# A four-layer graph network on one core: nine matrix frames to seven row frames in the loop, and a shorter ScalarE frame

## The chip, the cores and the metric

The kernel runs on one core of a Trainium2 chip. TensorE (PE) multiplies matrices, VectorE (DVE) and ScalarE (ACT) work on tiles in SBUF and read the matrix products out of PSUM, GpSimd (POOL) issues the gathers, and SyncE (SP) issues most other transfers. The engines run side by side and meet only at semaphores. The metric is the device time of the one launch in microseconds; lower is better.

## The reference

There are 3125 nodes with 64 features and 103125 edges, sorted by destination. Four layers follow one another, each added to its input and normalised by node:

```
edge_index = stack([src, dst])
x = layernorm(x + L0(x))   # per edge: x[src] @ weight[type], 16 types, summed by dst
x = layernorm(x + L1(x))   # mean of x[src] by dst, then concat([agg, x]) @ W.T + b
x = layernorm(x + L2(x))   # sum of x[src] * edge_weight by dst
x = layernorm(x + L3(x))   # four such weighted sums in a row, |differences|, @ fc_w.T + bias, prelu
```

A sum over edges is the same for every feature, so it is a product with a 3125 x 3125 matrix. Layer 1 needs the matrix of edge counts, layers 2 and 3 the matrix of edge weights (five products). Layer 0 depends on the edge's type and is summed edge by edge.

## The kernel before

**Edges, tiles and frames.** The sorted edges are cut into 806 tiles of 128. Four tiles (`G`) make a frame, so there are 202 frames (`NF`). Seven frames (`KF`), 28 tiles, make a block; there are 29 blocks (`NB`), the last of six frames. Each frame has two jobs that do not depend on each other.

**The matrix frame** adds the frame's edges to both matrices. VectorE makes the one-hot selectors: `sel_f` by source (L1100) and four `key_b` (L1103). ScalarE multiplies the keys by the edge weights into `key_w` (L827, four instructions) and casts the source selector to bf16 (L831). TensorE multiplies selectors by keys, four matmuls for the weights and four for the counts (L1578, with its sums in one of two pairs of PSUM banks). Then VectorE adds the first node's column to `stage` (L1080) and copies the counts of the second place (L1081), and ScalarE copies the rest out (L820, L821) in `put_out`. `stage` is a ring of two blocks of 125 columns. When a block of columns is complete, SyncE stores it to memory (L591).

**The row frame** is layer 0. GpSimd gathers the 128 rows of each tile, already multiplied by their type's weights, from `rel_rows` in memory (L726, four gathers for a frame, into one of two halves of `gathered`, one half for each block). VectorE makes the selector by destination (L1116 in the loop, L1111 after it), and TensorE sums the rows (L1589, sixteen matmuls). GpSimd may gather frame k of block b once row frame k of block b-2 has been summed (the wait on `rel_done` in `gather`), that is, at most fourteen row frames ahead. At the end of a block come a few instructions that turn its sums into `acc` (L1087 to L1096, L1562). Block 0 is done before the loop in another way, so GpSimd gathers frames 7 to 201, 778 tiles.

**The order of the work** is written out by hand and is the same on every engine. A hardware loop of `LOOPS` turns runs on TensorE, VectorE and ScalarE; its body has two halves, each of `SF` matrix frames, and row frames k = 0 to 6 of one block behind matrix frames 1 to 7 of the half. Before, `SF` is 8 and `LOOPS` is 12: a turn has sixteen matrix frames and fourteen row frames, and the loop covers 192 matrix frames. Behind it a tail of ten matrix frames is written out, with the row frames of block 25 spread as `AHEAD` says. After the tail 20 row frames are left (blocks `MID` = 26 to 28). Between the loop and the tail VectorE has some thirty small instructions that work out a flag (L1141 to L1169); where the flag is set, a general path is taken that this input never needs.

**The stage behind the frames.** When the last matrix frame is out, `last_w` and `last_c` are copied (L860, L1274), and SyncE starts to load the count matrix, 45 slices of which 40 come from memory, 937.5 KB each, into a ring of five places (L624). TensorE works on layer 1: the rest of the row frames, and, in its program behind every row frame from the fifth on, 36 early slices shared out evenly among them (L1677, L1680). The early slices cover the first 20 of 25 columns of nodes, whose layer 0 is complete by then. When the last row frame is summed, the last block is added, the remaining nodes are normalised (L1279 to L1290), and TensorE turns them (L1653), does the nine late slices, and goes on to the five weight products (L1756).

**ScalarE's frame.** `frame_values` (L545) loads one packed number and unpacks three from it: the place in the ring, the place in the pad, and the block that must be free. `put_out` uses the first two. It waits for `added` to reach f + 3 and for `evicted` to reach f + 2. VectorE increments `added` behind a wait on the same count of `evicted` (in `first_node`). Between and behind the two waits stand two increments of `act_passed`, which no engine waits for.

## Time and profile before

| | us |
|---|---|
| median of 3 runs | 1527.06 |
| lowest and highest | 1522.25, 1527.93 |
| the profiled execution's own time | 1524.67 |
| its span, first to last instruction | 1522.9 |
| PE busy in the span | 1164.9 (76%) |
| DVE busy | 808.6 (53%) |
| ACT busy | 785.2 (52%) |
| POOL busy | 778.0 (51%) |

The spans' shares are averages over three stages that have little in common: a preparation of some 90 us, the frames to about 957 us, and the matrix products behind them. An engine that is at 51% of the whole span may be the one that never stops in a part of it, so the rows below are read by stage.

### The profile page before, as it was taken

Reading aid. Unit: us, or ns where it says so; the run is one execution under the profiler, and the core shown is the slowest. Engines: PE = TensorE matmul, PEld = TensorE weight load, DVE = VectorE, ACT = ScalarE, POOL = GpSimd, SP = SyncE. Lnnn points to the kernel's source line nnn. Section 1 sums busy time; section 2 is a strip of 40 time slices with the busy share of each in tenths; the row PEclk is TensorE's granted clock in tenths of the full one; section 3 lists DMA queues with packets and bytes.
Section 4 is the critical chain, followed back from the end, with each engine's and each line's share of the span. In section 5 each row is a group of like instructions: output and inputs, shape, how many; then the busy total and the mean of one; then the engine's idle time right before and its main releaser. Section 6 shows DMA issues by size and latency. Waiting matters only on the chain.

```text
span 1522.9 us, 30280 instructions
## 1 busy us (share of the span) xinstructions
PE 1164.9 (76%) x9741; PEld 808.1 (53%) x9742; DVE 808.6 (53%) x2030; ACT 785.2 (52%) x1598; POOL 778.0 (51%) x843
## 2 busy tenths in 40 slices
PE   6777667676766767677667766677889999999994
PEld 3355555565555555556555555434445555555554
DVE  4668777787878778686767777611221100000215
ACT  4259778797978879797868868300000000000011
POOL 7677777777777777777777777771000000000000
PEclk9889899999999999898989988799999999999997
DMA  9517777897978778797879777699898989897971
GB/s 257 206 28 112 112 111 112 120 137 117 135 115 124 111 111 135 116 138 106 125 112 130 110 112 108 221 399 412 353 420 346 380 301 386 298 399 280 403 259 31
DMA packets 229158, 304.10 MB, mean 200 GB/s; under 512 B 182667, under 2 KB 186043, under 8 KB 229035
## 3 DMA queue, kind: packets, MB, share of 16 engines
q1 hardware_dynamic: 199955, 275.19, 69.0%
q0 software_dynamic: 26176, 26.63, 10.2%
q10 hardware_dynamic: 2904, 0.94, 0.3%
q8 instruction: 41, 0.67, 0.2%
q14 instruction: 82, 0.67, 0.2%
HBM read 210.36 MB, written 92.31 MB: 199 GB/s over the span
## 4 chain that ended last, share of the span: by engine, by line
PE 38%; POOL 15%; DMA 13%; issue 13%; DVE 10%; ACT 5%; DVEq 2%; SPq 2%; ACTq 1%
PE ps L1756 21%; POOL body L726 15%; PE ps L1578 8%; DMA body<-rel_rows,body 5%; DMA body<-counts_t 4%; ACT body L827 4%; DVE body L1103 3%; DMA body<-weights_t 3%; PE ps L1677 3%; SPq L591 2%; PE ps L1538 1%; PE ps L1450 1%; DVEq L545 1%; PE ps L1708 1%; DMA counts_t<-body 1%
## 5 line engine op out<-in xcount | busy, mean ns | idle before, releaser
L726 POOL DMA_INDIRECT body<-rel_rows,body x778 | 737.4, 948 | 237.3 <-issue 232.4
L1578 PE MATMUL ps<-body 128*128 128x175 f32 (+5 forms) x2418 | 483.9, 354 | 237.1 <-ACT body L827 225.0
L1578 PEld LDWEIGHTS ps<-body 128*128 128x128 f32 (+1 forms) x2418 | 376.0, 171 | 316.6 <-issue 264.9
L827 ACT ACTIVATE body<-body 128x175 f32<-128x175 bf16 (+3 forms) x808 | 327.6, 477 | 129.4 <-DVE body L1103 81.6
L1756 PE MATMUL ps<-body 128*64 128x375 f32 (+1 forms) x2250 | 351.0, 458 | 11.1 <-DMA body<-weights_t 8.3
L1756 PEld LDWEIGHTS ps<-body 128*64 128x64 f32 x2250 | 189.0, 135 | 164.7 <-issue 88.5
L1103 DVE TENSOR_SCALAR body<-body 128x175 bf16<-128x175 f32 (+3 forms) x808 | 245.4, 366 | 0.4 <-issue 0.4
L820 ACT COPY body<-ps 128x950 f32 x203 | 197.5, 973 | 40.9 <-DVE body L1081 40.6
L866 ACT COPY y_t<-ps 128x375 f32<-128x375 f32 (+1 forms) x45 | 20.2, 450 | 295.8 <-PE ps L1756 295.8
L1589 PE MATMUL ps<-body 128*64 128x65 f32 x3112 | 142.9, 235 | 31.2 <-DMA body<-rel_rows,body 23.0
L1080 DVE TENSOR_TENSOR body<-body,ps 128x50 f32 x203 | 50.5, 249 | 203.5 <-PE ps L1578 192.9
L1589 PEld LDWEIGHTS ps<-body 128*64 128x64 f32 x3112 | 117.6, 144 | 72.7 <-issue 51.6
L1100 DVE TENSOR_TENSOR body<-ps,body 128x512 f32<-128x512 f32 x202 | 137.6, 681 | 0.6 <-DVE ps L1067 0.3
L1081 DVE COPY body<-ps 128x475 f32 x203 | 132.4, 652 | 0.0
L1116 DVE TENSOR_TENSOR body<-ps,body 128x512 f32<-128x512 f32 x175 | 119.3, 682 | 6.0 <-issue 5.7
L831 ACT CAST body<-body 128x512 bf16<-128x512 f32 x202 | 121.8, 603 | 0.0
L1392 DVE COPY body<-ps 128x1024 f32<-128x1024 f32 (+1 forms) x6 | 5.9, 991 | 212.5 <-PE ps L1708 212.5
L821 ACT COPY body<-ps 128x475 f32 x203 | 113.7, 560 | 0.0
L1677 PE MATMUL ps<-body 128*64 128x375 f32 x400 | 86.5, 525 | 17.9 <-DMA body<-counts_t 17.1
L1677 PEld LDWEIGHTS ps<-body 128*64 128x64 f32 x400 | 37.8, 146 | 56.4 <-issue 31.6
L894 ACT COPY y_t<-ps 128x375 f32<-128x375 f32 (+1 forms) x9 | 4.0, 450 | 94.9 <-PE ps L1677 88.7
L1111 DVE TENSOR_SCALAR body<-body 128x128 f32<-128x128 f32 x78 | 17.4, 303 | 60.1 <-PE ps L1589 53.1
(220 smaller groups left out, 503.9 us busy)
## 6 DMA issues: line engine op xcount, KB each, us to landing
body<-weights_t SPq DMA_DIRECT2D x140, 937.5 KB, 8.3
weights_t<-body SPq DMA_DIRECT2D x120, 312.5 KB
counts_t<-body SPq DMA_DIRECT2D x120, 312.5 KB
body<-counts_t SPq DMA_DIRECT2D x40, 937.5 KB, 11.2
body<-rel_rows,body POOLq DMA_INDIRECT x778, 9.4
rel_rows<-body SPq DMA_DIRECT2D x12, 1024.0 KB, 7.3
body<-weights_t_last SPq DMA_DIRECT2D x25, 312.5 KB, 2.8
weights_t_last<-body SPq DMA_DIRECT2D x5, 312.5 KB
```

Source lines behind the costliest of these rows:

```text
L726: pool.indirect_dma_start(out=gathered[:, b % 2, G * k + s, 0:F], out_offset=None, in_=y_dram[:, :], in_offset=bass.IndirectOffsetOnAxis(a ...
L820: act.copy(stage[:, :, :, bass.ds(q + 1, FW - 1)], frame)
L827: last = act.activation(key_w[:, b, KO[s]:KO[s] + KW[s]], key_b[:, b, KO[s]:KO[s] + KW[s]], ACT.Copy, scale=e_stage[:, half, s0 + s, 2:3])
L831: act.copy(sel_b[:, b, :, :], sel_f[:, b, :, :]).then_inc(sel_ready, 1)
L1081: v.tensor_copy(stage[:, 1, :, bass.ds(q2 + 1, FW - 1)], ps[:, 2 * b + 1, 0:FC].rearrange("p (d c) -> p c d", c=CH)[:, :, 1:FW]).then_inc( ...
L1100: v.tensor_tensor(sel_f[:, b, :, :], numbers(G), e_stage[:, half, s0:s0 + G, 0:1].to_broadcast([P, G, P]), ALU.is_equal).then_inc(self_rea ...
L1103: last = v.tensor_scalar(key_b[:, b, KO[s]:KO[s] + KW[s]], iota_f[:, CH * SUB[s][0]:CH * SUB[s][1]], e_stage[:, half, s0 + s, 1:2], None, ...
L1116: v.tensor_tensor(dsel[:, b, :, :], numbers(G), d_stage[:, half, G * k:G * k + G].unsqueeze(2).to_broadcast([P, G, P]), ALU.is_equal).then ...
L1578: last = pe.matmul(ps[:, 2 * b + m, CH * SUB[s][0]:CH * SUB[s][1]], sel[:, b, s, :], key[:, b, KO[s]:KO[s] + KW[s]], start=(s == 0), stop= ...
L1589: last = pe.matmul(ps[p:p + P // 2, 6 + half, 0:D1], dsel[:, b, s, p:p + P // 2], gathered[:, half, G * k + s, :], start=(k == 0 and s == ...
L1677: last = pe.matmul(ps[half, bank, 0:GN].rearrange("p (b d) -> p b d", d=BLK), x1[:, c, :], m[:, :, ci, :], start=(c < ends[0] + 2), stop=( ...
L1756: last = pe.matmul(o, x[:, c, :], m[:, :, ci, :], start=(c < 2), stop=(c >= CH - 2))
```

## The change

Four things are changed. The body of the loop has nine matrix frames to seven row frames in each half (`SF` 8 to 9, `LOOPS` 12 to 11), so a turn has eighteen matrix frames and fourteen row frames, and the loop covers 198 matrix frames. The tail has four matrix frames, with one, two, two and two row frames behind them, and 34 row frames are left to the stage behind (`MID` 26 to 24) instead of 20. ScalarE no longer unpacks the block that it does not use, and its `put_out` waits for `added` alone. The tail's special load of `e_stage` is gone: the ordinary one now reads past the last tile, and a `memset` of sixteen columns makes that part defined.

```diff
-SF = 8
+SF = 9
 ST = SF * G
-LOOPS = 12
+LOOPS = 11
 SUMS = 2 * SF * LOOPS
 ROWS = 2 * KF * LOOPS + KF
-AHEAD = [0, 1, 1, 0, 1, 1, 0, 1, 1, 1]
-MID = NB - 3
+AHEAD = [1, 2, 2, 2]
+MID = NB - 5
...
-        def frame_values(eng, f):
+        def frame_values(eng, f, block=True):
...
-            return (nc.s_assert_within(eng.snap(packed % 512), FW, FW + RING - 1, skip_runtime_bounds_check_because="the table holds places in the ring"),
-                    nc.s_assert_within(eng.snap((packed // 512) % 32), 0, FW, skip_runtime_bounds_check_because="the table holds places in the pad"),
-                    eng.snap(packed // (512 * 32)))
+            places = (nc.s_assert_within(eng.snap(packed % 512), FW, FW + RING - 1, skip_runtime_bounds_check_because="the table holds places in the ring"),
+                      nc.s_assert_within(eng.snap((packed // 512) % 32), 0, FW, skip_runtime_bounds_check_because="the table holds places in the pad"))
+            return places + (eng.snap(packed // (512 * 32)),) if block else places
...
             def put_out(f, b, q, q2):
 
+
                 act.wait_ge(added, f + 3)
-                act.sem_inc(act_passed, 1)
-                act.wait_ge(evicted, f + 2)
-                act.sem_inc(act_passed, 1)
...
-                q, q2, _ = frame_values(act, f)
+                q, q2 = frame_values(act, f, False)
...
-                if j == 3:
-                    at = ST * (2 * LOOPS + 1)
-                    act.copy(e_stage[:, 1, 0:G * NF - at, :], e_all[:, at:G * NF, 0:3]).then_inc(staged, 1)
...
+            v.memset(e_all[:, NB * NT:ST * (2 * LOOPS + 1), 1], 0.0)
...
-                    if k >= 0:
+                    if 0 <= k < KF:
```

The last edit stands in VectorE's and in TensorE's loop. The instructions of a ScalarE frame, before:

```order
L831 CAST body<-body 128x512 [waits self_ready]
L815 REGISTER_ALU
L820 ISA [waits added,evicted]
L820 COPY body<-ps 128x50x19
L821 ISA
L821 COPY body<-ps 128x25x19
L545 ISA
L545 TENSOR_LOAD body
L545 ISA x2
```

and after:

```order
L829 CAST body<-body 128x512 [waits self_ready]
L816 REGISTER_ALU
L818 ISA [waits added]
L818 COPY body<-ps 128x50x19
L819 ISA
L819 COPY body<-ps 128x25x19
L545 ISA
L545 TENSOR_LOAD body
L545 ISA x2
```

What moved is only the wait: the two semaphore instructions that carried it and the increments, not shown as rows, are gone, and the number of register instructions is the same, so the third unpacked value cost ScalarE nothing before either.

The middle of VectorE's loop body, where one half ends and the other begins, before (L1100 starts a matrix frame, L1116 is a row frame's selector, and `staged` is waited for at the start of a half):

```order
L1116 TENSOR_TENSOR body<-ps,body 128x512 [waits rel_done]
L1100 TENSOR_TENSOR body<-ps,body 128x512 [waits win_done,staged]
...
L1081 COPY body<-ps 128x25x19
L1100 TENSOR_TENSOR body<-ps,body 128x512 [waits win_done]
...
L1081 COPY body<-ps 128x25x19
L1115 ISA [waits rows_staged]
L1116 TENSOR_TENSOR body<-ps,body 128x512 [waits rel_done]
```

and after (L1096 is what L1100 was, L1112 what L1116 was, L1077 what L1081 was):

```order
L1112 TENSOR_TENSOR body<-ps,body 128x512 [waits rel_done]
L1096 TENSOR_TENSOR body<-ps,body 128x512 [waits win_done]
...
L1077 COPY body<-ps 128x25x19
L1096 TENSOR_TENSOR body<-ps,body 128x512 [waits win_done,staged]
...
L1077 COPY body<-ps 128x25x19
L1096 TENSOR_TENSOR body<-ps,body 128x512 [waits win_done]
...
L1077 COPY body<-ps 128x25x19
L1111 ISA [waits rows_staged]
L1112 TENSOR_TENSOR body<-ps,body 128x512 [waits rel_done]
```

Two matrix frames without a row frame now follow one another where there was one.

The stage behind the frames on TensorE, near the end of the row frames (`slice_landed` marks a count slice, `rows_landed` a row frame), before:

```order
L1677 MATMUL ps<-body 64x375 [waits slice_landed_3]
L1677 MATMUL ps<-body 64x375 x4
L1677 MATMUL ps<-body 64x375 [waits slice_landed_4]
L1677 MATMUL ps<-body 64x375 x4
L1589 MATMUL ps<-body 64x65 [waits rel_out,rows_landed_0_0,dsel_ready]
L1589 MATMUL ps<-body 64x65 x7
L1677 MATMUL ps<-body 64x375 [waits slice_landed_0,part_copied]
L1677 MATMUL ps<-body 64x375 x4
```

and after:

```order
L1673 MATMUL ps<-body 64x375 [waits slice_landed_3]
L1673 MATMUL ps<-body 64x375 x4
L1585 MATMUL ps<-body 64x65 [waits rows_landed_1_6,dsel_ready]
L1585 MATMUL ps<-body 64x65 x7
L1673 MATMUL ps<-body 64x375 [waits slice_landed_4,part_copied]
L1673 MATMUL ps<-body 64x375 x4
L1673 MATMUL ps<-body 64x375 [waits slice_landed_0]
L1673 MATMUL ps<-body 64x375 x4
```

Before, two or three slices stand between two row frames; now one or two do, and each row frame's wait for its gathers stands ahead of the slices behind it.

## Rows read from the trace of the kernel before

**Rows 1.** Page: the gathers among the costliest groups of instructions.
```profile
L726 POOL DMA_INDIRECT body<-rel_rows,body x778 | 737.4, 948 | 237.3 <-issue 232.4
```

**Rows 2.** Timeline of POOL, first and last gather (start us, us, what, xcount, idle before).
```profile
59.57 1.05 POOL L726 DMA_INDIRECT body<-rel_rows,body  x1 [0.51 <-issue]
...
1032.84 0.94 POOL L726 DMA_INDIRECT body<-rel_rows,body  x1 [0.30 <-issue]
```

**Rows 3.** Timeline of all engines, one cycle of two frames in the loop.
```profile
520.42 1.62 ACT L827 ACTIVATE body<-body 128x175 f32<-128x175 bf16 x4 [0.40 <-DVE body L1103]
...
522.19 2.20 PE L1578 MATMUL ps<-body 128*128 128x175 f32 x12 [1.18 <-ACT body L827]
...
524.59 0.25 DVE L1080 TENSOR_TENSOR body<-body,ps 128x50 f32 x1 [0.72 <-PE ps L1578]
...
525.40 0.68 DVE L1116 TENSOR_TENSOR body<-ps,body 128x512 f32<-128x512 f32 x1
...
526.60 1.28 DVE L1103 TENSOR_SCALAR body<-body 128x175 bf16<-128x175 f32 x4
...
527.91 0.44 ACT L827 ACTIVATE body<-body 128x175 f32<-128x175 bf16 x1 [0.54 <-DVE body L1103]
```

**Rows 4.** Timeline of ACT: L820 of matrix frames 0 and 128.
```profile
90.84 0.97 ACT L820 COPY body<-ps 128x950 f32 x1
...
632.89 0.97 ACT L820 COPY body<-ps 128x950 f32 x1
```

**Rows 5.** Timelines of ACT, DVE and PE where the loop jumps back.
```profile
421.81 0.97 ACT L820 COPY body<-ps 128x950 f32 x1
...
428.31 1.62 ACT L827 ACTIVATE body<-body 128x175 f32<-128x175 bf16 x4 [5.07 <-issue]
...
430.07 6.56 PE L1578 MATMUL ps<-body 128*128 128x175 f32 x24 [5.71 <-ACT body L827]
430.34 0.97 ACT L820 COPY body<-ps 128x950 f32 x1
...
434.71 0.65 DVE L1081 COPY body<-ps 128x475 f32 x1
...
435.69 0.98 ACT L820 COPY body<-ps 128x950 f32 x1 [1.90 <-DVE body L1081]
```

**Rows 6.** Timeline of ACT: L820 of matrix frames 191 and 192 (across the loop's exit), and the last.
```profile
906.54 0.99 ACT L820 COPY body<-ps 128x950 f32 x1 [3.12 <-DVE body L1081]
...
918.44 0.97 ACT L820 COPY body<-ps 128x950 f32 x1
...
956.73 0.97 ACT L820 COPY body<-ps 128x950 f32 x1 [1.50 <-DVE body L1081]
```

**Rows 7.** Waits, 300 to 900 us (who waited for whom: us in total, times, longest).
```profile
ACT body L820 <- DVE body L1081: 27.0, 20, 4.3
PE ps L1589 <- DMA body<-rel_rows,body: 21.7, 15, 4.3
```

**Rows 8.** Timelines of SP, PE and DVE in the stage behind the frames.
```profile
963.38 2.85 SPq L624 DMA_DIRECT2D body<-counts_t  x5
...
1073.73 1.79 PE L1677 MATMUL ps<-body 128*64 128x375 f32 x9 [0.20 <-DMA body<-counts_t]
...
1075.68 0.39 PE L1589 MATMUL ps<-body 128*64 128x65 f32 x4
...
1080.93 0.49 DVE L1290 TENSOR_TENSOR body<-body,ln_r 128x320 f32<-128x320 f32 x1
```

**Rows 9.** Busy time by stretch (PE, PEld, DVE, ACT, POOL, clock, DMA share, GB/s).
```profile
1001.00:1050.00 49.00, 36.85 (x244) 20.62 (x244) 6.18 (x28) 1.89 (x4) 24.86 (x27) 0.86 1.02 401
```

**Rows 10.** DMA queues and issues, 960 to 1085 us.
```profile
q0 software_dynamic: 1888, 1.94, 5.9%
...
body<-counts_t SPq DMA_DIRECT2D x37, 937.5 KB, 11.9
...
body<-rel_rows,body POOLq DMA_INDIRECT x58, 4.9
```

More of the change, by code:

```diff
@@ L48 @@
 assert NB % 2 == 1 and TPB <= TP and LAST_F <= KF
-SF = 8
+SF = 9
 ST = SF * G
-LOOPS = 12
+LOOPS = 11
 SUMS = 2 * SF * LOOPS
 ROWS = 2 * KF * LOOPS + KF
-AHEAD = [0, 1, 1, 0, 1, 1, 0, 1, 1, 1]
-MID = NB - 3
-assert len(AHEAD) == NF - SUMS and sum(AHEAD) == KF and ROWS == KF * (MID - 1)
+AHEAD = [1, 2, 2, 2]
+MID = NB - 5
+assert NB * NT < ST * (2 * LOOPS + 1) <= TP and len(AHEAD) == NF - SUMS <= SF and sum(AHEAD) == KF and ROWS == KF * (MID - 1)
 ZS, ZB, ZW = 4, 11, 20
@@ L847, in _ @@
                 q, q2 = frame_sums(f, f % 2, j // SF, G * (j % SF))
-                if j == 3:
-                    at = ST * (2 * LOOPS + 1)
-                    act.copy(e_stage[:, 1, 0:G * NF - at, :], e_all[:, at:G * NF, 0:3]).then_inc(staged, 1)
                 put_out(f - 1, 1 - f % 2, q, q2)
-            q, q2, _ = frame_values(act, NF)
+            q, q2 = frame_values(act, NF, False)
             put_out(NF - 1, (NF - 1) % 2, q, q2)
@@ L1596, in _ @@
                     frame_sums(2 * SF * it + j, j % 2, G)
-                    if k >= 0:
+                    if 0 <= k < KF:
                         i = 2 * it + half + 1
```

## The prediction

> **What bounds the kernel now.** I read the busy time by stretch first, then the groups of instructions, the timelines of single engines, and last the waits. GpSimd is 51% busy over the span, but its 778 gathers take 737.4 us with 232.4 us of "issue" between them [rows 1]: it never waits for another engine. From the first to the last gather are 973.27 us [rows 2], or 1.2526 us for each of the 777 steps; a row frame of four costs it 5.01 us. GpSimd is thus saturated from 60 to 1034 us, and whatever makes it wait in that time moves its end.
>
> It is not what sets the pace of the loop at first. In the loop the pace is a ring through three engines [rows 3]: ScalarE weights the keys (L827 at 520.42), TensorE multiplies (L1578 at 522.19, 2.20), VectorE takes the sums (L1080 at 524.59), makes a row frame's selector (L1116 at 525.40) and the selectors of the frame after next (L1103 at 526.60), and ScalarE starts again at 527.91. That is 7.49 us for two frames. Eight turns of the loop, 128 frames, took 632.89 - 90.84 = 542.05 us [rows 4], 67.76 us a turn. Part of it is the jump back: L820 comes 8.53 us after the one before it, ScalarE idle for 5.07 us of "issue", and TensorE does the first frame at half speed (24 matmuls in 6.56 us, where twelve take 2.20) [rows 3, 5].
>
> A turn of fourteen row frames costs GpSimd 56 x 1.2526 = 70.1 us, more than the loop's own 67.8. So the loop eats the lead that GpSimd has at the start, and later waits for gathers: 21.7 us in 15 waits [rows 7]. Twelve turns of 67.76 from 90.84, with 3.4 us for the flag's instructions at the exit (11.90 from one L820 to the next instead of 8.53 [rows 5, 6]), end at 907.4; the trace has 918.44. The last turns lost 11.0 us.
>
> Behind the frames the bound is the load of the count matrix: 401 GB/s at a DMA share of 1.02 [rows 9], TensorE's slices waiting for it up to 1073.73 [rows 8]. The last row frame is summed at 1076.07, between it and the end of the normalisation lie 5.35 us, and everything later follows from there. The last gather was issued at 1032.84 [rows 2] and landed some 4.9 later [rows 10], so GpSimd has 38 us in hand there.
>
> **The change part by part.**
>
> *The loop.* Each turn gains two matrix frames without row frames. One more step of the ring for two frames costs 7.49 us with a row selector in it and 6.9 without (L1116 to L1100 or L1103 are steps of 0.60 [rows 3]). The upper bound is the mean frame outside the jump: (67.76 - 4.8) / 16 = 3.94, two are 7.9; 4.8 is the jump's excess, 8.53 - 3.75. I take 7.2, in the middle of the two prices of the ring: a turn of 74.96 us. Eleven turns and the exit: 90.84 + 824.6 + 3.4 = 918.8 for the L820 of frame 198.
>
> *The tail.* Four steps of L820: the first 5.35 as behind a jump [rows 5], three at about 3.9 (two row frames put 0.60 more on VectorE, not always on the ring); 17 us. The last matrix frame is out at 935.9, against 956.73 [rows 6]: 20.8 us earlier. Of these one jump is 4.8, the waits for gathers 11.0, and the rest fourteen row frames that are no longer among the matrix frames.
>
> *What is late next: the gathers.* The fourteen row frames have only moved, and GpSimd has the same 778 gathers. Its wait on `rel_done` stops it fourteen row frames ahead of TensorE. A turn now takes 75.0 and its gathers 70.1, so the lead grows by one frame a turn from about seven and reaches fourteen in the last three or four turns. The last stop sets the end. Frames up to 174 are issued, running free, by 59.57 + 168 x 5.01 = 901.3; frame 175 has to wait until row frame 161, the first of the tail, is summed: 918.8, less 0.3 as TensorE starts before that L820 (430.07 and 430.34), plus 4.35 for its first frame behind the exit (6.56 - 2.21), plus 0.7 for the rows: 923.6. So GpSimd stands still for 22.3 us in all, and the last gather is issued at 1055.1. Behind the frames it isn't stopped again: by 955 it is at frame 181, and row frame 169 is summed before.
>
> *The stage behind.* Row frame 200 is issued 2.5 us before the end, at 1052.6, and lands 4.9 later [rows 10]; it is summed in 0.7; the two slices that now stand before row frame 201 take 2 x 2.1 (nine matmuls 1.79 [rows 8], a slice is ten and the gap behind it); that one takes 0.4. The end of the rows is 1062.9, against 1076.07: 13.2 us earlier. The load of the slices would by itself end 20.8 earlier than 1076.1, plus the room that some 32 more gathers take in the queues there (5.9% of 125 us for 58 [rows 10], 0.13 us each, 4.1 us): 1059.4. The rows are later by 3.5 us, so they decide. The fourteen further row frames are 9.8 us of TensorE, hidden in its idle time there (36.85 of 49 us busy [rows 9]); without that cover they would cost up to those 9.8.
>
> *The ScalarE frame.* Two semaphore instructions less for each of 203 frames; the register instructions stay. The trace has no row for such an instruction. Below: nothing, since L820 waited in only 20 of the some 142 frames between 300 and 900 us [rows 7]; a loss has no reason, as nothing is added. Above: where ScalarE did wait, L820 began 0.33 us after VectorE's copy ended (434.71 + 0.65 to 435.69 [rows 5]), against 0.03 in L827's wait [rows 3]; 0.3 x 20 waits is 6 us in that stretch [rows 7]. If it stood on the ring in every frame at 0.1 us, it would be 20 us. I take nothing, because in those waits VectorE, not ScalarE, is the later of the two. The `memset` of sixteen columns and the larger copies (108 for 96 columns) are below 0.2 us.
>
> *Sum.* 1524.67 - 13.2 = 1511.5 for an execution like the profiled one; the median of before lies 2.4 above it, so 1514.
>
> **The rivals.**
>
> *A. The gain is given back in the stage behind.* The pieces are in the program: each row frame's wait for gathers now stands ahead of the slices behind it. If the 9.8 us of row sums are exposed and gathers land as late as 4 us more, the 13.2 are gone: 1514 + 13.8 = 1528. For it: TensorE and DMA are both near their limits there. Against it: the ring holds five slices, 12 us of transfer, and GpSimd's pace lies behind the slices' only in the last ten row frames.
>
> *B. The ScalarE instructions were on the ring.* At 0.1 us a frame the loop ends 20 us earlier, and the stop of GpSimd shrinks with it: 1494. For it: L827 and L820 alone keep ScalarE busy for 2.6 us of the ring's 3.75 a frame. Against: the ring as the rows show it goes from L827 to L827 and never through L820.
>
> *C. Slower: TensorE's clock falls in the pair of matrix frames without rows.* TensorE then loses its 0.69 us of rows in two frames running, twice a turn. A frame at 1.2 GHz takes 4.35 instead of 2.20, and TensorE is on the ring, so each of 22 places costs 2.15: 47 us, or 1514 + 47 = 1561. It ends above before as soon as a turn exceeds 76.2 us, when about six places in ten pay. For it: behind the jump, after 5.71 us idle, the frame is slow [rows 5]. Against: after the idle 1.18 us in the ring it ran in 2.20 [rows 3], and a pair without rows leaves gaps of about the same length. The Trainium skill, "TensorE: Matmul & The Clock Gate" (HAM oscillation), says that small idle gaps between groups of matmuls can be enough to make the clock swing between its two levels; by that the pair would be at risk, and 1561 the time. By the rows the gaps of the ring left the clock alone, and I go by them.
>
> **How the numbers follow.** About 0.5% (7.6 us) is what can be told from no change here. The forecast gets 0.62, A 0.18, B 0.09, C with all that makes a turn dearer than 76.2 us 0.11. Each microsecond of a turn is 11 us of the result: between 74.7 and 75.6 lie 1511 and 1521, and with a frame pair at 6.5 to 8.3 some 1506 to 1526. B pulls the lower end to 1500, A puts the upper at 1527, a little inside its own time. Faster needs a turn below 75.5: 0.69; within 0.5%: 0.20; slower: 0.11.
>
> **What would show it.** Right: a turn of 75 us in ScalarE's timeline; no wait of TensorE for gathers in the loop; GpSimd idle behind TensorE's row sums (L1585) from somewhere in the seventh or eighth turn, some 22 us in all; the last gather near 1055; the last matrix frame near 936; row frame 201 waiting for its gathers and not for slices; from the normalisation on the same 441 us as before (1522.9 - 1081.4). Wrong: a turn above 76 or below 74, TensorE's matrix frames at 4.35 us elsewhere than behind the jump, GpSimd never idle, or slices that still wait for DMA until the last row frame.

## The result: slower by 4.4%, and the profile after

The changed kernel takes 1591.85 us (median of 4 runs, 1590.55 to 1596.41), the kernel before beside it 1524.65. The ratio is 1.0441, with a 95% interval of 1.0424 to 1.0458. The prediction said 1514: it had the sign wrong and missed by 78 us. The profiled execution has a span of 1594.6 us against the 1509.7 that the prediction's sum comes to (1511.5 less the 1.8 around the span): 84.9 us too little.

From the page of the changed kernel; columns as in [rows 1]:

```profile
span 1594.6 us, 29885 instructions
PE 1156.7 (73%) x9741; PEld 797.1 (50%) x9742; DVE 811.4 (51%) x2073; ACT 782.1 (49%) x1593; POOL 781.0 (49%) x843
q14 instruction: 126, 1.03, 0.3%
PE 39%; issue 17%; DVE 12%; ACT 10%; POOL 7%; DMA 6%; DVEq 4%; SPq 2%; ACTq 1%; POOLq 0%
L726 POOL DMA_INDIRECT body<-rel_rows,body x778 | 740.4, 952 | 341.8 <-issue 263.2
```

The engines have nearly the same work as before. GpSimd's gathers take 740.4 us (737.4 in [rows 1]), but it was idle for 341.8 us ahead of them instead of 237.3. The third line is a queue of the kind "instruction", through which engines fetch their instructions: 126 packets; in before it was 82. (The other queue of that kind has 42 and 41.) Then the end of the gathers, in GpSimd's timeline:

```profile
936.99 0.95 POOL L726 DMA_INDIRECT body<-rel_rows,body  x1 [0.30 <-issue]
970.19 1.00 POOL L726 DMA_INDIRECT body<-rel_rows,body  x1 [32.25 <-issue]
...
1139.68 0.94 POOL L726 DMA_INDIRECT body<-rel_rows,body  x1 [0.30 <-issue]
```

The last gather is 84.6 us later than the predicted 1055.1, and the span is 84.9 longer: the whole miss arrives through GpSimd. From the last gather to the end of the span it is 454.9 us here; 455 to 456 us it is also in e9 and e15 below. (Before it was 490, as the slices and not the rows were last.) GpSimd stood still for 106 us in all, 22.3 were predicted. One stop of 32.3 us, ahead of block 24 (the row of 970.19), was not foreseen at all.

Why so late? The loop. Its turns are as predicted between the jumps, and its jumps are not. This table is worked out from ScalarE's timeline of the changed kernel (a jump is the distance of the two L818 around it; in before twelve of them, the exit counted, were 7.3 to 11.9 us, 104.5 in sum); the DMA share is taken from 1 us behind the first L818 to 2 us ahead of the second:

| turn | without its jump, us | jump, us | DMA share |
|---|---|---|---|
| 1 | 68.4 | 14.98 | 1.21 |
| 2 | 69.5 | 20.56 | 1.16 |
| 3 | 65.5 | 14.82 | 0.88 |
| 4 | 66.7 | 8.01 | 0.26 |
| 5 | 65.9 | 9.44 | 0.86 |
| 6 | 65.7 | 19.24 | 1.12 |
| 7 | 65.7 | 15.13 | 0.91 |
| 8 | 66.2 | 8.61 | 0.24 |
| 9 | 67.9 | 9.40 | 0.92 |
| 10 | 66.4 | 17.59 | 1.17 |
| 11 (exit) | 65.5 | 10.91 | 1.23 |

Six jumps of 14.8 to 20.6 us make 51.1 of the 52.5 us by which the ten exceed 8.53 each. The share of a jump is a coarse measure: turns 5 and 9 have 9.4 us at 0.86 and 0.92. At the jump of turn 5 (484.60 to 494.04) the store was issued only after it had begun. The worst one, at the end of turn 2. Timelines of ScalarE, VectorE, TensorE and SyncE in the changed kernel, two pieces of its chain of waits (start us, us, what), and the busy time by stretch (columns as in [rows 9]):

```profile
244.00 0.55 ACT L819 COPY body<-ps 128x475 f32 x1
261.65 1.62 ACT L825 ACTIVATE body<-body 128x175 f32<-128x175 bf16 x4 [17.10 <-issue]
...
242.16 0.65 DVE L1077 COPY body<-ps 128x475 f32 x1
251.16 0.69 DVE L1096 TENSOR_TENSOR body<-ps,body 128x512 f32<-128x512 f32 x1 [8.35 <-issue]
251.94 1.26 DVE L1099 TENSOR_SCALAR body<-body 128x175 bf16<-128x175 f32 x4
...
242.87 2.21 PE L1574 MATMUL ps<-body 128*128 128x175 f32 x12 [0.53 <-DVE body L1077]
263.42 5.16 PE L1574 MATMUL ps<-body 128*128 128x175 f32 x15 [18.35 <-ACT body L825]
...
241.26 10.40 SPq L591 DMA_DIRECT2D counts_t<-body  x5
...
486.51 3.96 SPq L591 DMA_DIRECT2D weights_t<-body  x5
...
244.55 8.26 issue
252.88 8.12 issue
...
244.00:261.00 17.00, 1.08 (x7) 0.58 (x6) 4.44 (x12) 0.55 (x2) 12.73 (x15) 0.64 1.18 159
```

ScalarE's next input (L1099's keys) is ready at 253, yet it does nothing until 261.65, and the chain puts that time down to "issue" in two pieces of just over 8 us. In before the same two pieces, at the jump of [rows 5], are

```profile
423.24 2.25 issue
...
425.55 2.11 issue
```

VectorE, which had no idle time put down to issue at a jump before, has 8.35. And SyncE's store of a finished block (L591) was being issued (241.26, over 10.40 us; the row of 486.51 is the store of turn 5): the DMA engines are 1.18 busy in this stretch, 0.25 in ScalarE's wait of [rows 5]. The waits of the changed kernel, over the whole span, say the same (us in total, times, longest):

```profile
PE ps L1574 <- ACT body L825: 295.7, 160, 18.3
POOL body L726 <- PE ps L1585: 78.6, 20, 15.3
ACT body L825 <- issue: 76.1, 6, 17.1
DVE body L1096 <- issue: 48.1, 8, 8.4
```

In before ScalarE's was 45.7 us in 9, and VectorE had none at L1100, the same instruction.

**The theory** to be tested: an engine whose loop body is too long fetches instructions at the jump back. The fetch goes through the DMA engines and is short when they are quiet (some 5 us for ScalarE), long when block stores fill them. In the profile of before it was quiet there (shares of 0.16 to 0.48 over its jumps), for a turn of 16 frames covers 8192 edges, 248 nodes, 1.99 blocks of stores: each turn the stores fall in the same place, and that was not at the jump ([rows 5] lie 19 us behind the issue of a store). 18 frames cover 2.23 blocks, and the stores wander across the jump. **Its rivals**: the stores hold the loop up by themselves (a block that isn't free); VectorE's longer body alone does it; or it is GpSimd's stop at the flag. The first of them the changed kernel's own trace answers: VectorE waited there for a block to be stored for 6.2 us in 2 waits over the whole span, in before for 7.2 us in 4.

The Trainium skill, "Runtime: NRT & Kernel Launch" (Instruction fetch mechanics), has the first half: instruction memory is a small first-in, first-out store, and "a taken branch whose target isn't in the current 2-page window forces a DMA fetch of the target page before execution can continue". The 126 packets against 82, and idle time of that kind at the jumps alone, agree. It speaks of 512 instructions of room on most engines. Here a body of 240 instructions on ScalarE needed no fetch and one of 268 did, and on VectorE one of 332 needed none and one of 366 did (e1, e4, e9, e14; counted in the program), and the measurement decides.

### The profile page after: what moved, and what is told of

Its sections match the earlier page's. It is cut to its first block, busy times and chain, and to the rows that moved or that the text cites. A ratio compares the mean times of both kernels' runs of the same rounds, so it can differ in the third digit from the quotient of the medians.

```text
span 1594.6 us, 29885 instructions
## 1 busy us (share of the span) xinstructions
PE 1156.7 (73%) x9741; PEld 797.1 (50%) x9742; DVE 811.4 (51%) x2073; ACT 782.1 (49%) x1593; POOL 781.0 (49%) x843
## 3 DMA queue, kind: packets, MB, share of 16 engines
q14 instruction: 126, 1.03, 0.3%
## 4 chain that ended last, share of the span: by engine, by line
PE 39%; issue 17%; DVE 12%; ACT 10%; POOL 7%; DMA 6%; DVEq 4%; SPq 2%; ACTq 1%; POOLq 0%
PE ps L1752 20%; PE ps L1574 14%; ACT body L825 8%; POOL body L726 7%; DVE body L1099 5%; DMA body<-weights_t 3%; DVEq L545 2%; SPq L591 2%; DMA counts_t<-body 2%; PE ps L1534 1%; PE ps L1446 1%; PE ps L1673 1%; DVE body L1076 1%; DVE body L1096 1%; ACTq L545 1%
## 5 line engine op out<-in xcount | busy, mean ns | idle before, releaser
L726 POOL DMA_INDIRECT body<-rel_rows,body x778 | 740.4, 952 | 341.8 <-issue 263.2
L1574 PE MATMUL ps<-body 128*128 128x175 f32 (+5 forms) x2418 | 476.8, 350 | 318.2 <-ACT body L825 295.7
L1574 PEld LDWEIGHTS ps<-body 128*128 128x128 f32 (+1 forms) x2418 | 372.2, 169 | 398.8 <-issue 349.4
L1752 PEld LDWEIGHTS ps<-body 128*64 128x64 f32 x2250 | 187.1, 135 | 168.1 <-issue 93.5
L1099 DVE TENSOR_SCALAR body<-body 128x175 bf16<-128x175 f32 (+3 forms) x808 | 243.4, 362 | 4.2 <-issue 3.0
L818 ACT COPY body<-ps 128x950 f32 x203 | 197.2, 972 | 30.1 <-DVE body L1077 30.1
L1585 PE MATMUL ps<-body 128*64 128x65 f32 x3112 | 137.4, 231 | 46.0 <-DMA body<-rel_rows,body 31.9
L1096 DVE TENSOR_TENSOR body<-ps,body 128x512 f32<-128x512 f32 x202 | 137.4, 680 | 54.8 <-issue 48.1
L1585 PEld LDWEIGHTS ps<-body 128*64 128x64 f32 x3112 | 111.7, 140 | 93.6 <-issue 84.4
L1077 DVE COPY body<-ps 128x475 f32 x203 | 132.1, 651 | 4.2 <-issue 4.1
L1112 DVE TENSOR_TENSOR body<-ps,body 128x512 f32<-128x512 f32 x161 | 109.6, 682 | 5.3 <-issue 5.3
L1107 DVE TENSOR_SCALAR body<-body 128x128 f32<-128x128 f32 x134 | 30.0, 311 | 83.5 <-PE ps L1585 83.4
L1673 PEld LDWEIGHTS ps<-body 128*64 128x64 f32 x400 | 39.5, 150 | 30.3 <-issue 21.0
```

Source lines behind the costliest of these rows:

```text
L726: pool.indirect_dma_start(out=gathered[:, b % 2, G * k + s, 0:F], out_offset=None, in_=y_dram[:, :], in_offset=bass.IndirectOffsetOnAxis(a ...
L818: act.copy(stage[:, :, :, bass.ds(q + 1, FW - 1)], frame)
L1077: v.tensor_copy(stage[:, 1, :, bass.ds(q2 + 1, FW - 1)], ps[:, 2 * b + 1, 0:FC].rearrange("p (d c) -> p c d", c=CH)[:, :, 1:FW]).then_inc( ...
L1096: v.tensor_tensor(sel_f[:, b, :, :], numbers(G), e_stage[:, half, s0:s0 + G, 0:1].to_broadcast([P, G, P]), ALU.is_equal).then_inc(self_rea ...
L1099: last = v.tensor_scalar(key_b[:, b, KO[s]:KO[s] + KW[s]], iota_f[:, CH * SUB[s][0]:CH * SUB[s][1]], e_stage[:, half, s0 + s, 1:2], None, ...
L1574: last = pe.matmul(ps[:, 2 * b + m, CH * SUB[s][0]:CH * SUB[s][1]], sel[:, b, s, :], key[:, b, KO[s]:KO[s] + KW[s]], start=(s == 0), stop= ...
```

## The experiments

The chips differ, so a ratio is always to the kernel before on the same chip: 1525 to 1527 us on two of them, 1568 and 1571 on two others, and 1541 for one of the first two on another occasion (e12).

### e1: the ScalarE edit alone

```diff
-                act.sem_inc(act_passed, 1)
-                act.wait_ge(evicted, f + 2)
-                act.sem_inc(act_passed, 1)
-                q, q2, _ = frame_values(act, f)
+                q, q2 = frame_values(act, f, False)
```

SF and LOOPS as before; ScalarE's loop body has 240 instructions instead of 272 (in the changed kernel 268).

> The kernel before with nothing changed but ScalarE's frame: one wait instead of two, no third unpacked value. Theory 'phase' (the changed kernel's turns end while a block of columns is being stored, and the instruction fetch at the jump back waits behind the stores): jumps stay at 8 to 9 us from one copy out to the next, time 1520 to 1527. Theory 'ScalarE's diet is the harm' (the removed wait lets something run into something else): 1540 or more. A gain is possible if ScalarE's body, 240 instead of 272 instructions, needs one fetch less at the jump: jumps of 6 to 7 us and 1505 to 1515.

1527.71 us against 1568.01, ratio 0.9745 (0.9725 to 0.9765). Nine of the twelve jumps are 3.3 to 4.5 us, five of these with a DMA share of 0.99 to 1.20, where before had 7.3 at the least. ScalarE has no idle time behind "issue" at any of them. The page has

```profile
q14 instruction: 26, 0.21, 0.1%
```

against 82 packets. So the fetch is ScalarE's, and goes when the body is short. The edit also takes a wait out of every frame, and no run gave this body its length back with instructions that do nothing. That it is the fetch and not the wait is read from the packets and from the idle time that is gone. The jumps of 6 to 7 us and the 1505 to 1515 us that were held possible did not come: the jumps are shorter, and the turns still took 64 to 72 us. That is the gathers: TensorE waited 67.8 us for them in 36 waits, so GpSimd had become the bound of the loop.

### e6: the same body, moved

```diff
+            for _ in range(32):
+                act.sem_inc(act_passed, 1)
```

ahead of ScalarE's loop in e1, so that the body of 240 ends where that of before ended.

> The kernel before with ScalarE's short frame and 32 semaphore increments ahead of ScalarE's loop, so that the loop's body keeps its 240 instructions but ends 32 instructions later, where the body of the kernel before ended. Theory 'place': what decides on a fetch is where the body's end lies, the jump is 8 to 20 us again with five or six packets of instructions a turn, and the time is near that of the kernel before. Theory 'length': the jumps stay at 3.5 to 4.5 us and the time within 0.5% of the short frame alone.

Jumps of 3.3 to 6.1 us, no or one packet a turn from the third turn on: the length counts, not the place. The time is 1525.44, ratio 1.0003 (0.999 to 1.0015). On this chip, where a fetch is cheap, the loop is bound by the gathers without it, and leaving it out alone brings nothing.

### e4 and e13, with e12: VectorE's longer body alone

```diff
+                for _ in range(34):
+                    v.sem_inc(dve_passed, 1)
```

at the end of VectorE's loop body in before: 366 instructions, as in the changed kernel. e12 is the kernel before, beside e13.

> The kernel before with 34 more semaphore increments at the end of VectorE's loop body, 366 instructions as in the changed kernel instead of 332. Theory 'length of the loop's body': VectorE now shows idle time of 4 to 8 us called issue at the jump, the jumps of the loop grow by several us and the time to 1550 or more, with more packets on the instruction queue. Theory 'phase': the jumps stay below 10 us, since ScalarE's own fetch is the longer one, and the time at 1520 to 1535.

> The kernel before as it is, profiled beside e13 and e14 on one chip: one kernel was timed at 1525 us on one chip and at 1568 to 1571 on another, so what a jump costs has to be read from a pair. If the jumps make that difference too, jumps on the slower chip are above the 104.5 us (twelve, with the exit) of the profile shown; else the difference stands in the other stages. Either way instruction packets are 5 to 7 a turn.

> The kernel before with 34 semaphore increments at the end of VectorE's loop body (366 instructions instead of 332, as many as in the changed kernel), beside e12. If the longer body's fetch is what makes quiet jumps dearer, jumps cost 35 to 45 us more in sum than in e12, instruction packets go from 5 to 7 up to 10 to 12, and the time rises by 5 to 40 us, less than the jumps where GpSimd's lead covers them. If it is only work of the increments themselves, jumps cost below 15 us more.

e4: 1578.90 us against 1568.01, ratio 1.0067 (1.0043 to 1.009), packets 5 to 7 a turn up to 10 to 12, VectorE 87.9 us behind issue in 11 waits. The pair: e12 1542.43, e13 1556.05 us. Jumps 125.7 and 134.5 us in sum, the last matrix frame at 979.2 and 992.1, the last gather at 1037.2 and 1050.5. The fetch is there as expected (packets 10 to 12), but the jumps cost 9 us more, not 35 to 45: both engines fetch at the same time, and one fetch hides most of the other. Below 15 us was what had been put down for "only work of the increments themselves". The packets, and pieces of 2.8 to 7.9 us of "issue" behind the increments in the eight turns in which the chain of waits runs through VectorE, speak against that as the whole, but the increments do take time of their own, some 3 us a turn (see e16). So with the stores away from the jump the longer body is worth at most 13 us, a fifth of the loss. It reaches the last gather through the flag: GpSimd stops there for 14.3 us in e13 and not in e12.

### e3 and e8: the stores held four frames longer

```diff
-                sp.wait_ge(evicted, frames)
+                sp.wait_ge(evicted, frames + 4)
```

and the same for `added`: the stores fall across every jump. e3 is before with this edit; e8 is e1 with it, and so has no fetch of ScalarE.

> The kernel before, but SyncE starts to store a block four frames later than it could, so that the stores of every second block lie across the jump back of the loop (in the kernel before they begin some 20 us ahead of it). The loop's code is the same to the instruction. Theory 'phase': the jumps take 12 to 20 us instead of 8.5, the time rises by 40 to 90 us to 1565 to 1615. Theory 'length of the loop's body': jumps and time stay (1520 to 1530), unless VectorE waits for a free block, which would show as waits of L1080 for SyncE in the middle of a turn.

> e1 with the stores of each block held four frames longer, as in e3, so that they lie across the jumps; the ScalarE body is short (240 instructions), so nothing is fetched at a jump. If slow jumps come from a fetch that queues behind the stores, the jumps stay at 3.3 to 6 us even where the DMA engines are over 0.9 busy, and what is left of the slowdown of e3 is the held stores themselves (waits for free blocks): 60 to 80% of it goes. If the stores delay jumps by themselves, through a wait of some engine on a DMA at the loop's end, jumps are 15 to 25 us as in e3.

e3: 1880.41 us, ratio 1.1989 (1.1961 to 1.2017), far above the 1565 to 1615 expected, its eleven jumps 19.3 to 25.0 us. ScalarE's fetch, timeline of e3 at the same jump as above, and the stretch:

```profile
253.04 0.55 ACT L821 COPY body<-ps 128x475 f32 x1
271.46 1.62 ACT L827 ACTIVATE body<-body 128x175 f32<-128x175 bf16 x4 [17.87 <-issue]
...
252.00:271.00 19.00, 2.73 (x28) 2.14 (x28) 4.09 (x12) 1.59 (x3) 13.22 (x14) 0.70 1.20 143
```

With before's own body and its 5 to 7 packets, the fetch takes 17.9 us instead of 5.1: the stores do that. Eleven such waits are 15.8 to 19.2 us long. e8: 1866.39 us, ratio 1.1879, ten of its jumps 3.7 to 4.5 us at DMA shares of 1.20 to 1.26, and no idle time of ScalarE behind issue. So the fetch half of the theory holds, and the expectation that most of e3's slowdown would go with it is wrong: 14 us of some 310 (and these across two chips). The waits of e8:

```profile
DVE body L1077 <- SPq L603: 433.8, 24, 22.7
POOL body L726 <- PE ps L1586: 274.9, 44, 17.8
```

VectorE waits up to 22.7 us for a block that the late store has not freed. Held stores are dear by themselves, so e3's time proves nothing on the changed kernel, where stores aren't held; only its jump does.

### e7, e10 and e18: the changed kernel again; e2 and e11: the flag

```diff
-            for b in range(1, MID):
+            for b in range(1, MID + 2):
...
-            for b in range(MID, NB):
+            for b in range(MID + 2, NB):
```

GpSimd waits for `flag_ready` between these two loops. VectorE sets the flag when the loop is left (L1165). With MID at 24 GpSimd waits two blocks of gathers earlier than with 26; the edit puts the wait back to block 26.

> The changed kernel once more, on the chip of the other experiments, as what the run with the later flag wait is held against. Every theory expects it slower than the kernel before of the same call; theory 'flag' expects it 25 to 35 us slower than the run with the wait moved (1615.5), 1640 to 1650; theory 'the stage behind is slow for another reason' expects it at 1610 to 1620.

> The changed kernel, but GpSimd waits for the flag ahead of block 26, where it stood before, instead of ahead of block 24. Theory 'flag' (GpSimd stands still for 33 us ahead of block 24, until VectorE has worked out the flag behind the loop, and the row frames that are left end the first layer late): the stop of 33 us in GpSimd's timeline is gone, the last gather near 1110 instead of 1140, time 1560 to 1570. Theory 'the stage behind the frames is slow for another reason (more row sums between the slices)': the time stays at 1585 to 1597.

> The changed kernel as it is, beside e11 on the same chip: 1.04 times the kernel before, jumps of 145 to 150 us in sum, GpSimd stopped for about 33 us ahead of block 24.

> The changed kernel with GpSimd's wait for the flag two blocks later (26 instead of 24), beside e10 on the same chip. If the stop at the flag costs what it takes from GpSimd at the end, the time is 25 to 33 us below e10. If the stop only takes the place of the stop at the 14-frame lead, it is within 5 us of e10.

e7: 1591.34, ratio 1.0429 (1.0404 to 1.0453), as the first time. e2: 1615.50, ratio 1.03 (1.0259 to 1.034), last gather 1163.7, on a chip where before takes 1568, so the times expected of e2 and e7 cannot be held against each other. The pair on one chip: e10 1635.66, e11 1618.16 us; last gather 1180.4 and 1157.8. The jumps of e10 are 164.0 us in sum, not the 145 to 150 expected. The times differ by 17.5 us, between the two values expected: the stop of 33 us goes, and 22.6 of it arrive at the last gather. Of the rest, 6.3 us are a loop that ended later in e11 (1019.5 against 1013.2 for the L818 behind the exit), and GpSimd stops longer at its lead of fourteen row frames. The flag is a part of the loss, about a quarter (17.5 of 64.4). The other 46.9 are put down to the jumps; no run had the frames of the changed kernel without its fetches.

### e5, e9: what the change wanted, without its costs

e5 takes from the change the eleven turns and the short ScalarE frame, but leaves SF at 8: 26 matrix frames behind the loop, with the row frames of one block spread over them, and MID at 24. e9 is e5 with eight matrix frames taken to the front, ahead of the loop:

```diff
+            for f in range(HEAD):
+                frame_sums(f, f % 2, G)
             with pe.Fori(0, LOOPS) as it:
                 for j in range(2 * SF):
-                    frame_sums(2 * SF * it + j, j % 2, G)
+                    frame_sums(2 * SF * it + (HEAD + j), j % 2, G)
```

and likewise on ScalarE and VectorE. 18 matrix frames are then left for the tail, and the flag comes earlier.

> ScalarE's short frame, eight matrix frames a half as before, but eleven turns and a tail of 26 matrix frames with seven row frames, so that 34 row frames are left to the stage behind as in the changed kernel. Theory 'fetch' (the change loses where its longer loop bodies make ScalarE and VectorE fetch instructions at the jump, and in GpSimd's wait for the flag; moving row frames out of the loop is sound): jumps of 3.5 to 4.5 us as in the run with the short frame alone, the flag ready before GpSimd reaches block 24, the last matrix frame near 930 instead of 959, time 25 us under the short frame alone, 1495 to 1510. Theory 'the 34 row frames in the stage behind are themselves dear': no gain over the short frame alone, 1520 to 1540.

> The short ScalarE body of e1 (240 instructions) and eleven turns of 16 frames, with 8 matrix frames without row frames put ahead of the loop, so that GpSimd gathers rows meanwhile and the loop need not wait for them; 18 matrix frames stand behind the loop. Vector engine body 332 instructions, as before. If the turn's floor is the ring of the three engines (7.49 us for two frames, a bit over 60 us a turn with its row frames) and a jump costs 3.5 us without a fetch, then a turn takes 63 to 66 us instead of 70, the last matrix frame ends about 893 to 910, GpSimd is never stopped behind its start, its last gather is at about 1034, and the time is 1485 to 1500 us. If the turn is bound by gathers all the same, turns stay at 70 and the time is 1520 to 1530.

e5: 1518.64, ratio 0.9954 (0.9939 to 0.9969), short of what was expected: its turns are bound by the gathers (TensorE waits 76.1 us for them), and GpSimd is held for 14.8 us at 939, not by the flag, which was set at 842.5, but at its lead of fourteen, by row frames that now come late behind the loop:

```profile
953.84 0.95 POOL L726 DMA_INDIRECT body<-rel_rows,body  x1 [14.80 <-PE ps L1588]
```

e9: 1495.54 us against 1571.25, ratio 0.9521 (0.9491 to 0.955). Ten whole turns take 62.4 to 70.3 us and their jumps 3.35 to 8.92; the seven of these jumps that have a DMA share of 1.08 to 1.18 take 3.35 to 4.15. So a busy DMA does not by itself lengthen a jump. The last L818 is at 920.6 (893 to 910 were expected), and GpSimd is never held:

```profile
1037.16 0.94 POOL L727 DMA_INDIRECT body<-rel_rows,body  x1 [0.30 <-issue]
```

### e14 and e16, with e15, e17 and e18: VectorE's longer body where ScalarE fetches nothing

e14 and e16 are e9 with the 34 increments of e4 in VectorE's body, and nothing else. e15, e16, e17 (before) and e18 (the changed kernel) ran on one chip.

> e9 with the same 34 increments: nothing but the length of VectorE's loop body changes (332 to 366). In e9 the jumps cost 3.3 to 7.7 us though the DMA engines are 0.92 to 1.45 busy at each. If a fetch behind block stores is what the changed kernel pays, jumps rise to 12 to 22 us, 110 to 190 us in sum, the last matrix frame ends 100 to 170 us later and the time is 1570 to 1650 us on a chip where e9 takes 1495. If a fetch has its 8.5 us whatever the DMA engines do, jumps are 8 to 10 us, 55 us more in sum, hidden in part, and the time is 1500 to 1550.

> e9 once more, now on one chip with e16, e17 and e18: e9 (ratio 0.9521) and e14 (ratio 1.000) were timed on different chips, so the 34 instructions between them have no paired price. Ratio to the kernel before between 0.95 and 0.98, near 0.95 if the chip is one on which the kernel before takes 1570 us (there the fetch that e9 leaves out is dearer), near 0.98 if it takes 1525. Jumps 3.3 to 7.7 us, no idle time of ScalarE or VectorE put down to issue above 2.5 us in the loop.

> e14 beside e15. If VectorE's fetch is 6 to 7 us a turn and on the path, as e14's trace has it (64.1 us in ten waits), the time is 30 to 50 us above e15, the last matrix frame 35 to 60 us later and GpSimd stopped for 20 to 30 us at the flag. If e14's distance to e9 was the chip and not the fetch, the two are within 10 us.

> The kernel before on the same chip. ScalarE's waits put down to issue at the jumps: 5 us each where the kernel takes 1525, 6.5 to 10 each (as in e12) where it takes 1540 to 1570; instruction packets 5 to 7 a turn on both.

> The changed kernel on the same chip: ratio 1.037 to 1.048. Both ScalarE and VectorE have waits put down to issue at the jumps, ScalarE's 11 to 18 us where the DMA engines are over 0.9 busy in them; together 115 to 150 us.

| | median us | ratio | last matrix frame | last gather | idle behind issue at jumps, ScalarE + VectorE |
|---|---|---|---|---|---|
| e15 (e9) | 1491.96 | 0.9771 (0.9748 to 0.9793) | 913.2 | 1035.2 | 0 + 0 |
| e16 (e15, longer VectorE body) | 1521.23 | 0.9953 (0.9932 to 0.9975) | 943.2 | 1050.7 | 0 + 55.8 in 10 |
| e17 (before) | 1524.56 | 0.9981 (0.9962 to 1.0) | 955.7 | 1035.8 | 31.4 in 6 + 0 |
| e18 (changed) | 1592.01 | 1.042 (1.0376 to 1.0464) | 988.6 | 1137.5 | 85.4 in 7 + 46.7 in 8 |

Thirty-four instructions that do nothing cost 29.3 us, 30 at the last matrix frame, a little below what was expected of e16; GpSimd stops for 8.6 us at the flag where 20 to 30 were expected. e18's waits are 132.1 us in sum, within the 115 to 150 put down for it. In e16 the jumps cost 58.8 us more in sum than in e15; half of it is covered, as e15's loop waits for gathers (56.3 us in 30 waits) and that of e16 does not. e16, VectorE's waits, its timeline at one jump, two pieces of its chain of waits there, and its timeline at the exit:

```profile
DVE body L1105 <- issue: 55.8, 10, 5.7
...
384.72 0.69 DVE L1105 TENSOR_TENSOR body<-ps,body 128x512 f32<-128x512 f32 x1 [5.47 <-issue]
...
381.58 0.07 issue
...
381.79 2.71 issue
...
865.03 1.90 DVE L1151 TENSOR_TENSOR body<-body 1x808 f32<-1x808 f32 x2 [2.58 <-issue]
```

These 5.5 us are not all fetch. The chain shows the increments as a row of pieces of 0.07 us, one every 0.09, some 3 us in all, the first of them beside VectorE's last instruction; behind them stands one piece of 2.71 us, and in the ten jumps of e16 it is 2.71 to 2.95. At the exit, where the loop does not jump back, the same increments leave VectorE idle for 2.58 us and that piece is missing. So where no other fetch hides it VectorE's fetch costs some 2.8 us a turn, the increments nearly as much again, and the 29.3 us are the price of both; no run separates them.

e14 on its chip: 1540.36, ratio 1.000, its ten waits 6.0 to 7.3 us but for the first, while the DMA engines were 0.7 to 0.9 busy. Its ten jumps are 9.3 to 11.2 us, and with the exit 58.9 us more in sum than those of e9 on its chip. Of the two cases put down for e14 that is nearly the second, a fetch of the same length whatever the DMA engines do (55 us more, 1500 to 1550). But no jump of e14 met a full store (shares of 0.15 to 0.56 over its jumps), so the first case was not put to the test. The jumps of 3.3 to 7.7 us and the shares of 0.92 to 1.45 which that expectation gives for e9 were read eight frames beside the jumps, as the eight frames at the front had been left out of the count; at the jumps they are 3.35 to 8.92 and 0.27 to 1.18.

Sorted by the DMA share during it, a fetch without increments gives a row. VectorE: 2.71 to 2.95 us at 0.13 to 0.26 (e16), 2.8 to 4.6 at 0.20 to 0.72 (e14), and in the changed kernel, as its idle time, 4.4 and 4.8 at 0.60 and 0.54, and 7.3 to 8.4 at 1.14 to 1.22 (four waits). ScalarE, whose fetch has two pieces one behind the other (8.26 and 8.12 above): 3.8 to 5.7 in sum at 0.15 to 0.41 (before), 11.5 to 17.1 in five waits of the changed kernel at 0.90 to 1.21, 15.8 to 19.2 at 1.15 to 1.20 (e3). Both grow to about three times. Two waits of the changed kernel don't fit: a sixth of ScalarE of 5.9 us at 0.98, and one of VectorE of 4.0 at 0.95.

## Why the prediction was wrong, point by point

**Turn without its jump: right.** Predicted 74.96 - 8.53 = 66.4 us, measured 65.5 to 69.5, 733.5 for eleven where 730.7 were forecast. The ring of [rows 3] bore two more frames at the price taken from it. TensorE did the pair of frames without rows in the middle of a turn at full speed, so rival C did not occur, though it alone had named a slower kernel. TensorE's timeline of the changed kernel in turn 2, 2.21 us each against 2.20 in [rows 3]:

```profile
206.06 2.21 PE L1574 MATMUL ps<-body 128*128 128x175 f32 x12 [0.92 <-ACT body L825]
209.41 2.21 PE L1574 MATMUL ps<-body 128*128 128x175 f32 x12 [1.15 <-DVE body L1077]
```

What the Trainium skill says there ("TensorE: Matmul & The Clock Gate", A second HAM failure mode: psum-queue depth-cycling), that frequent short idle times between groups of matmuls can make the clock swing, did not come to bear: gaps of 0.92 and 1.15 us left the clock alone. As forecast, no row frame waited for gathers in the loop: 31.9 us of such waits all lie behind 972.

**Jump back: this step failed.** The prediction took 8.53 us from [rows 5] and used it eleven times as a constant. It read the 5.07 us behind "issue" as a fixed price of jumping. It was a fetch, a transfer, and its length depends on what else the DMA engines do. The kernel before has an instruction queue with 82 packets, 5 to 7 a turn, and its stores always in one place of the turn; neither entered the sum. Ten jumps measured 137.8 us where 85.3 were forecast: 52.5 us. The exit was 1.0 less, the turns 2.8 more, the start 0.6 earlier, so L818 of frame 198 came at 972.44 instead of 918.8. Of these 53.6, VectorE's body of 366 instructions by itself makes 13 at most (e13 against e12, increments included), and perhaps nothing: the quiet jumps of the changed kernel, 8.0 and 8.6 us, are no longer than those of before, though VectorE fetches there too. The rest is the stores across the jump, shown in the changed kernel by these 8.0 and 8.6 at shares of 0.26 and 0.24 beside 14.8 to 20.6 at 0.88 and more, and in e3 by one edit. The phase as the reason for that (1.99 against 2.23 blocks a turn) is worked out and fits the table (0.23 of a block a turn brings the store back to the jump every four to five turns), but the changed kernel was not run with another phase.

**What stops GpSimd: this step failed too.** "GpSimd stands still for 22.3 us in all" counted one of its two waits. The prediction priced the flag's instructions at the exit for the loop, 3.4 us, but not GpSimd's own wait for that flag ahead of block MID, which the edit of one line moved from block 26 to 24. In before GpSimd reached block 26 at 936 and the flag was set at 914 (L1169 at 914.08, over 0.14): no row of its trace shows the wait. With the prediction's own numbers: frame 168 would be reached at 59.57 + 161 x 5.01 = 866.2; the gathers went on 2.25 us before that L818 (970.19 to 972.44), so at 916.6, a stop of 50 us in place of the later one of 22; 133 more steps of 1.2526 end at 1083.2, 28 us behind the 1055.1. With 455 us behind it that is 1538 us of span, some 15 more than before. So even with perfect jumps the change would have been slower: an estimate, as no such kernel was run. 28.1 from the flag and 53.6 from the late loop are 81.7 of the 84.6 us. For the flag, e10 and e11 measured 22.6 at the last gather, with a loop that ended 6.3 later in e11.

**The slices and the rows behind: right in direction.** The rows decide, not the slices, as forecast. In the changed kernel TensorE's last row frame waits for gathers:

```profile
1145.36 0.46 PE L1585 MATMUL ps<-body 128*64 128x65 f32 x8 [1.71 <-DMA body<-rel_rows,body]
...
1151.11 0.49 DVE L1286 TENSOR_TENSOR body<-body,ln_r 128x320 f32<-128x320 f32 x1
```

From the normalisation (1151.6) to the end of the span are 443.0 us, 441.5 in before. So in this kernel what was lost at the last gather was lost at the end. (Between e11 and e10, 22.6 us there were 17.5 in the time.)

**The ScalarE frame: nothing, right here by luck.** It was weighed as time on the ring. What it can be worth is the length of the body: from 272 to 240 it removes a fetch of 5 us and more a turn (e1). SF at 9 took that back, 268 instructions, so the changed kernel got nothing of it.

**The rivals.** A and B did not occur. The slower side was given 0.11 and one mechanism, the clock; the two that did it, a fetch behind stores and the moved wait, were in no case.

## What to carry to other kernels

A gap named "issue" at a hardware loop's jump can be a fetch, and it was one here. It can also hold instructions that have no rows, as half of the gap in e16 did. Count the packets of the instruction queue per turn, look at the pieces of the chain, and see whether the body can be made short enough to need no fetch before making it longer. What a jump costs must be read together with what the DMA engines do at that moment, and a new number of steps per turn changes that moment. And when a constant moves, look up every wait that is placed by it, on every engine, also those that never waited before: here one number moved work and a wait together. e9 is what follows: the short body, matrix frames without rows at the front to give the gathers their lead, and a GpSimd that is never held; 1491.96 and 1495.54 us, ratios 0.9771 and 0.9521. Its loop is not free of waits: TensorE waits for gathers for 56.3 us in e15 and 18.2 in e9, and VectorE for a free block for 44.9 us in e9.

## What the runs showed of the hardware

A chip can be slower for one kernel and hardly for another. Between 200 and 800 us e15 and e9, one kernel on two chips, moved nearly the same bytes through the queue of stores and table loads (packets, MB, share of 16 engines):

```profile
q1 hardware_dynamic: 121315, 59.19, 67.0%
```

```profile
q1 hardware_dynamic: 121611, 59.33, 78.1%
```

The transfers take a sixth more time on the second. The kernel without fetches takes nearly the same on both (1491.96 and 1495.54 us), the kernel before takes 1526.96 and 1571.25. What before has and that kernel has not is the fetch at every jump. e1 and e6 point to it as the difference: with the fetch of ScalarE gone, 40 us are gained on a chip where before takes 1568, nothing on one where it takes 1525. So do e12 and e17, both the kernel before: 1542.43 us with 125.7 us of jumps, and 1524.56 with 101.9. That it is the whole of the 44 us was not measured. Nor is it a fixed property of a chip: the one of e12 had given 1525 beside e5 and e6.
